# Scale search of a multi-layer kernel on eight cores: stacked halves, two 64-column passes, and an earlier build of each unit

### Which function is being tuned?

```python
wb = w.reshape(O, I // 64, 64)
amax = jnp.max(jnp.abs(wb), axis=-1, keepdims=True)
base = jnp.maximum(amax, 1e-08) / QMAX                  # QMAX = 15
for s in np.linspace(0.4, 1.0, 16):
    scale = base * s
    deq = jnp.clip(jnp.round(wb / scale), -QMAX, QMAX) * scale
    err = jnp.sum((deq - wb) ** 2, axis=-1, keepdims=True)
    best_scale = jnp.where(err < best_err, scale, best_scale)
    ...
```

### What does the change do?

The high and the low half are still made on all 128 partitions. Four transfers of 128 KB per group then copy them into a second tile, in which partitions 0 to 63 hold the high halves of 64 rows and partitions 64 to 127 the low halves of the same rows, for each of the two sets of 64 rows. The matrix of minus ones becomes 128 x 64 (two negated identities, one above the other), so that one matmul with 64 columns of weights subtracts high and low half together and writes 64 rows of PSUM. Two of them, on rows 0 to 63 and 64 to 127, stand in place of the two full ones, and the full matmul of the rounded value follows as before. The unit of the next group is built at slot 5 in place of 8, ScalarE takes its high half at slot 7 in place of 10, VectorE its low half at 8 in place of 12, and the choice of the best scale moves from slot 5 to 12. The load of a later group moves from slot 9 to 6 in the order of the transfers.

```diff
@@ -166,6 +166,7 @@
 STEP = 0.04
 FIRST = 10
 SUBNORMAL = 512.0
+ROWS = 64
 
 
 class ScaleSearch:
@@ -206,16 +207,19 @@
         self.runit = st.sbuf("ss_runit", [P, GB])
         self.best = st.sbuf("ss_best", [P, GROUPS * GB])
         self.shrink = st.sbuf("ss_shrink", [P, SHRINKS])
-        self.halves = st.sbuf("ss_halves", [P, self.UNITS, 2, GL], F16)
+        self.halves = st.sbuf("ss_halves", [P, 2, GL], F16)
+        self.stack = st.sbuf("ss_stack", [P, self.UNITS, 2, GL], F16)
         self.add = st.sbuf("ss_add", [P, SHRINKS, P], BF16)
-        self.minus = st.sbuf("ss_minus", [P, P], F16)
+        self.minus = st.sbuf("ss_minus", [P, P // 2], F16)
         self.consts = st.sem("ss_consts")
+        self.minus_ready = st.sem("ss_minus_ready")
         self.loaded = [st.sem(f"ss_loaded{k}") for k in range(2)]
         self.own = st.sem("ss_own")
         self.absolute = st.sem("ss_absolute")
         self.unit_ready = st.sem("ss_unit_ready")
         self.high_ready = st.sem("ss_high_ready")
         self.low_ready = st.sem("ss_low_ready")
+        self.stacked = st.sem("ss_stacked")
         self.rounds = st.sem("ss_rounds")
         self.differed = st.sem("ss_differed")
         self.squared = st.sem("ss_squared")
@@ -245,6 +249,15 @@
         sp.dma_start(self.wt[:, g % 2, :],
                      self.weights[:, g * self.GL:(g + 1) * self.GL]).then_inc(self.loaded[g % 2], 16)
 
+    def stack_halves(self, sp, g):
+
+        wait(sp, self.differed, 2 * SHRINKS * (g - 1))
+        for part, ready in ((0, self.high_ready), (1, self.low_ready)):
+            sp.wait_ge(ready, g + 1)
+            for row in range(2):
+                sp.dma_start(self.stack[part * ROWS:(part + 1) * ROWS, g % self.UNITS, row, :],
+                             self.halves[row * ROWS:(row + 1) * ROWS, part, :]).then_inc(self.stacked, 16)
+
     def start_sp(self, sp):
         self.load(sp, 0)
         self.load(sp, 1)
@@ -254,16 +267,18 @@
         if i == 0:
             self.load(sp, 2)
 
-        if at == 9 and g + 3 < self.GROUPS:
+        if at == 6 and g + 3 < self.GROUPS:
             self.load(sp, g + 3)
+        if at == 8 and g + 1 < self.GROUPS:
+            self.stack_halves(sp, g + 1)
 
     def start_pool(self, pool):
 
         nc = self.nc
         for s in range(SHRINKS):
             nc.gpsimd.memset(self.shrink[:, s:s + 1], self.shrinks[s])
-            nc.gpsimd.tensor_scalar(self.add[:, s, :], self.ident[:], -SUBNORMAL * (FIRST + s), None, ALU.mult)
-        nc.gpsimd.tensor_scalar(self.minus[:], self.ident[:], -1.0, None, ALU.mult).then_inc(self.consts, 1)
+            last = nc.gpsimd.tensor_scalar(self.add[:, s, :], self.ident[:], -SUBNORMAL * (FIRST + s), None, ALU.mult)
+        last.then_inc(self.consts, 1)
 
     def pool_slot(self, pool, n):
         g, s = self.tile_and_shrink(n)
@@ -280,7 +295,8 @@
         g, s = self.tile_and_shrink(n)
         if n == 0:
             pe.wait_ge(self.consts, 1)
-        pe.wait_ge(self.low_ready, g + 1)
+            pe.wait_ge(self.minus_ready, 1)
+        pe.wait_ge(self.stacked, 64 * (g + 1))
         pe.wait_ge(self.rounds, n + 1)
         for k in range(2):
             at = slice(k * 512, (k + 1) * 512)
@@ -290,9 +306,9 @@
             if bank in self.users:
                 pe.wait_ge(self.squared, self.users[bank] + 1)
             self.users[bank] = u
-            for half in range(2):
-                nc.tensor.matmul(acc, self.minus[:], self.halves[:, g % self.UNITS, half, at],
-                                 start=(half == 0), stop=False)
+            for row in range(2):
+                nc.tensor.matmul(acc[row * ROWS:(row + 1) * ROWS, :], self.minus[:],
+                                 self.stack[:, g % self.UNITS, row, at], start=True, stop=False)
             nc.tensor.matmul(acc, self.add[:, s, :], self.below[:, n % self.RING, at].bitcast(F8),
                              start=False, stop=True).then_inc(self.differed, 1)
 
@@ -303,7 +319,7 @@
 
     def take_high(self, act, g):
         act.wait_ge(self.unit_ready, g + 1)
-        self.nc.scalar.activation(self.halves[:, g % self.UNITS, 0, :], self.unit[:, g % self.UNITS, :],
+        self.nc.scalar.activation(self.halves[:, 0, :], self.unit[:, g % self.UNITS, :],
                                   ACT.Copy).then_inc(self.high_ready, 1)
 
     def start_act(self, act):
@@ -315,7 +331,7 @@
         g, at = i // SHRINKS, i % SHRINKS
         if at == 2 and 1 <= g < self.GROUPS - 1:
             self.take_absolute(act, g + 1)
-        if at == 10 and g + 1 < self.GROUPS:
+        if at == 7 and g + 1 < self.GROUPS:
             self.take_high(act, g + 1)
         n = i - self.SQUARE
         if not 0 <= n < self.STEPS:
@@ -342,13 +358,14 @@
                                 ALU.mult).then_inc(self.unit_ready, 1)
 
     def take_low(self, dve, g):
-        k = g % self.UNITS
         dve.wait_ge(self.high_ready, g + 1)
-        self.nc.vector.tensor_tensor(self.halves[:, k, 1, :], self.unit[:, k, :], self.halves[:, k, 0, :],
+        self.nc.vector.tensor_tensor(self.halves[:, 1, :], self.unit[:, g % self.UNITS, :], self.halves[:, 0, :],
                                      ALU.subtract).then_inc(self.low_ready, 1)
 
     def start_dve(self, dve):
         self.chain = Chain(dve, self.own)
+        self.nc.vector.scalar_tensor_tensor(self.minus[:], self.ident[:, 0:ROWS], -1.0, self.ident[:, ROWS:P],
+                                            ALU.mult, ALU.subtract).then_inc(self.minus_ready, 1)
         self.build_unit(dve, 0)
         self.take_low(dve, 0)
 
@@ -362,11 +379,11 @@
                                     self.blocks(self.error[:, n % self.ERRORS, :]),
                                     AX.X, ALU.add).then_inc(self.summed, 1)
         g, at = i // SHRINKS, i % SHRINKS
+        if at == 5 and g + 1 < self.GROUPS:
+            self.build_unit(dve, g + 1)
         if at == 8 and g + 1 < self.GROUPS:
-            self.build_unit(dve, g + 1)
-        if at == 12 and g + 1 < self.GROUPS:
             self.take_low(dve, g + 1)
-        if at == 5 and 1 <= g < self.GROUPS:
+        if at == 12 and 1 <= g < self.GROUPS:
             self.choose(dve, g - 1)
 
     def choose(self, dve, g):
@@ -2266,6 +2283,7 @@
                 sp.dma_start(rows[:, 0:NT, :], w["x"].rearrange("(t p) d -> p t d", p=P)).then_inc(loaded, 16)
                 sp.dma_start(rows[:, NT:NT + OT, :], w["x_own"].rearrange("(t p) d -> p t d", p=P)).then_inc(loaded, 16)
                 sp.dma_start(rows[:, NT + OT, :], w["x"][N - 1].partition_broadcast(P)).then_inc(loaded, 16)
+                search.stack_halves(sp, 0)
                 sp.wait_ge(loaded, 48)
 
             @block.gpsimd
```

### What does the profiler show before the change?

The page is one execution under the profiler, slowest core; times in us unless marked ns, Lnnn a source line. Parts: engine busy times, 40 slices in busy tenths (PEclk is TensorE's granted clock), DMA queues, the critical chain, the costliest instruction groups (busy, mean ns, idle before and its releaser), DMA issues. The chain is left out here.

```text
span 1492.2 us, 15254 instructions; the slowest of 8 cores (1473.8 to 1492.2 us)
## 1 busy us (share of the span) xinstructions
PE 1084.0 (73%) x4930; PEld 578.4 (39%) x4936; DVE 976.0 (65%) x1567; ACT 664.0 (44%) x1272; POOL 483.7 (32%) x443
## 2 busy tenths in 40 slices
PE   0568878865558778589886788983476699957547
PEld 0223343432223333248332344542463467635224
DVE  3857644576876988891976664536976678748730
ACT  1377634645634555462734444321340565523122
POOL 3421211205523444260614220004500797616200
PEclk9789968986888999795997999997688799968869
DMA  3300000005300000290000000006000331114100
GB/s 102 105 1 1 15 0 15 1 15 191 126 15 29 15 15 15 69 341 14 15 0 36 0 1 1 1 1 243 0 1 13 124 112 43 36 60 132 38 21 19
DMA packets 18881, 73.86 MB, mean 49 GB/s; under 512 B 3153, under 2 KB 4306, under 8 KB 14834
## 3 DMA queue, kind: packets, MB, share of 16 engines
q1 hardware_dynamic: 18802, 72.88, 14.6%
HBM read 72.35 MB, written 0.52 MB: 49 GB/s over the span
## 5 line engine op out<-in xcount | busy, mean ns | idle before, releaser
L273 POOL TENSOR_SCALAR ss_below<-ss_unit 128x1024 uint8<-128x1024 f32 x256 | 284.1, 1110 | 573.8 <-PE psum L296 493.3
L294 PE MATMUL psum<-ss_halves,ss_minus 128*128 128x512 f16 x1024 | 334.1, 410 | 149.1 <-ACT ss_error L326 93.2
L361 DVE TENSOR_REDUCE ss_errors<-ss_error 128x16 f32<-128x1024 f32 x256 | 298.6, 1210 | 61.6 <-ACT ss_error L326 56.6
L326 ACT ACTIVATE ss_error<-psum 128x512 f32<-128x512 f32 x512 | 279.8, 607 | 74.7 <-PE psum L296 50.0
L294 PEld LDWEIGHTS psum<-ss_halves,ss_minus 128*128 128x128 f16 x1024 | 96.2, 103 | 322.6 <-issue 237.2
L296 PE MATMUL psum<-ss_below,ss_add 128*128 128x512 fp8e4 x512 | 208.7, 408 | 0.0
L296 PEld LDWEIGHTS psum<-ss_below,ss_add 128*128 128x128 bf16 x512 | 53.2, 104 | 71.2 <-issue 18.7
L1839 ACT ACTIVATE gq_probs<-psum,gq_nmx 128x512 f32<-128x512 f32 x64 | 43.4, 683 | 51.7 <-DVE gq_nmx L1866 51.7
L159 PE MATMUL psum<-gq_k_parts,gq_queries 128*128 128x512 f16 x192 | 49.1, 395 | 20.4 <-DVE gq_k_parts L1860 16.8
L1569 POOL TENSOR_SCALAR qw_clipped<-qw_level 128x2048 bf16<-128x2048 int8 x8 | 21.0, 2627 | 124.1 <-DVE qw_level L1592 124.0
L1813 PE MATMUL psum<-gq_probs_t,gq_v_cur 128*128 128x256 f32 x256 | 60.4, 380 | 0.0
(11 more groups left out here) (388 smaller groups left out, 2074.4 us busy)
## 6 DMA issues: line engine op xcount, KB each, us to landing
ss_w<-in_w_quantised SPq DMA_DIRECT2D x16, 512.0 KB, 3.8
bf_whole<-in_d_w SPq DMA_DIRECT2D x8, 1024.0 KB, 6.5
qw_w<-in_w_quantised SPq DMA_DIRECT2D x8, 1024.0 KB, 13.2
lw_wq<-in_Wq SPq DMA_DIRECT2D x1, 4096.0 KB, 29.4
out_weights<-in_Wo SPq DMA_DIRECT2D x1, 4096.0 KB, 40.8
s_whole<-in_W0g SPq DMA_DIRECT2D x4, 1024.0 KB, 5.9
s_whole<-in_W1g SPq DMA_DIRECT2D x16, 256.0 KB, 2.7
lw_kcq<-in_w_kc_q SPq DMA_DIRECT2D x1, 3072.0 KB
```

What stands on the lines that cost most here:

```text
L273: self.nc.gpsimd.tensor_scalar(self.below[:, n % self.RING, :], self.unit[:, g % self.UNITS, :], -1.0 / (FIRST + s), QMAX, ALU.mult, ALU.a ...
L294: nc.tensor.matmul(acc, self.minus[:], self.halves[:, g % self.UNITS, half, at], start=(half == 0), stop=False)
L326: self.nc.scalar.activation(self.error[:, n % self.ERRORS, k * 512:(k + 1) * 512], self.psum[:, self.bank_of[2 * n + k], :], ACT.Square, b ...
L361: nc.vector.tensor_reduce(self.errors[:, g % 2, :, s], self.blocks(self.error[:, n % self.ERRORS, :]), AX.X, ALU.add).then_inc(self.summed, 1)
```

### How fast was the old version?

| | |
|---|---|
| time, median of 3 runs | 1549.76 us |
| lowest and highest run | 1499.77, 1564.63 us |
| profiled execution: time, span of its slowest core | 1493.94, 1492.2 us |
| spans of the eight cores | 1473.8 to 1492.2 us |
| busy share of the span: PE, DVE, ACT, POOL | 73, 65, 44, 32% |
| matmuls of L294 in 100 to 320 us, 440 to 600, 600 to 712, 760 to 945 | 171, 252, 133, 152 |
| wait of PE at L294 for ACT L326, 440 to 600 us and 640 to 945 us | 22.1, 34.6 us |
| load of a 512 KB group of weights, median from issue to landing | 3.8 us |
| loads of 4096 KB in the latent weights stage, issue to landing | 29.4, 40.8 us |
| share that the DMA engines were busy, 600 to 660 us | 0.55 |

### Faster or slower?

Run time went up by 1.5%.

| | before | after |
|---|---|---|
| time, median of the runs | 1524.76 us | 1521.22 us |
| lowest and highest run | 1490.37, 1564.63 us | 1518.56, 1524.70 us |
| ratio of comparable runs, 95% interval | | 1.0154 (1.0112 to 1.0196) |
| profiled execution: time, span of its slowest core | 1493.94, 1492.2 us | 1520.94, 1519.1 us |
| granted clock, median of the eight cores | 0.870 | 0.845 |

The change makes the kernel slower by 1.5%, about 23 us. The two medians hide it, because some runs of the kernel before were disturbed (1549.76 and 1564.63 us); the ratio leaves those out.

The account below looks back on a forecast made before the run. VectorE (1.14 us a slot) was taken to bound the dense stretch, TensorE to be busiest in the graph attention. Terms 6 + 23 + 3 - 6 = 26 us off 1500 gave 1474 us, range 1448 to 1518.

Parts of the forecast that it names:

- 32 us were forecast from the passes saved: Gains over the whole kernel: 6 us in the dense stretch, 23 us in the two attentions, 3 us in the rest.
- two passes in place of three, if pairs run at once, so 0.43 us less a slot: Search on TensorE: 64-column pairs run at once, saving 0.43 us a slot at full clock, 110 us over 256 slots.
- most of TensorE's saving is off the path, 23 us come back in the two attentions and 6 in the dense stretch: VectorE paces 440 to 600 us, leaving 6 us; graph attention's 18 and latent attention's 16 lose a third to waits.
- eight slots ahead of need: Group borders: four added 128 KB transfers a group take about 4 us and are issued eight slots before needed.
- "6 us" for copies behind the large loads: Latent weights stage: copies queued behind loads of 29 to 41 us hold TensorE, partly hidden in the stage's wait; 6 us lost.
- building sooner moves work and adds none: Search slots: building the next group's unit earlier moves VectorE's work and adds none; no separate size given.
- The strongest way to the slower side: Pairs run serially, saving nothing; copies behind large loads hold TensorE some 30 us at two borders: 1532 us; slower, chance 0.09.

Follow-up runs that it names:

- the fastest kernel of all: The changed kernel with all search passes 64 columns wide and the twelfth group neither copied nor waited for: 1473.98 us, ratio 0.9881 to the kernel before.

### Why was the prediction wrong?

**Main cause.** The forecast was 26 us less; the kernel became 1.5% slower (1.0112 to 1.0196), about 23 us. The main cause is the copies that stack the halves, which TensorE has to wait for at borders between two groups: 23.5 us at one border, some 9 in the broadcast layer and 1 each in the two attentions. With the copies and the wait for them left out from the third group on (the kernel then subtracts the halves of earlier groups) and all else as in the changed kernel, the ratio was 0.9980 (0.9946 to 1.0014), 26 us less. The sum, each part from the ratio of one run to that of the next: the new order of slots alone 7 us less, the mixed column widths about 4 us more (7 to 8 by the mean over all cores), the copies 26 us more. The largest single piece is the twelfth group: its four 128 KB copies were issued behind 13.8 MB of loads for the latent weights, landed up to 34 us after their issue (2.4 us in the median of all), and held TensorE 23.5 us. With this one group uncopied the ratio was 1.0082, 11 us less; in the version with 64-column passes only, the same edit took 22.6 us off.

Of the 49 us between forecast and outcome, though, the larger part is a gain that did not come: 32 us were forecast from the passes saved, and the next step is why there were none.

**The step "two passes in place of three, if pairs run at once, so 0.43 us less a slot" failed.** The pairs do run at once: both end within 0.41 us. What the step left out is the passage between widths. In the evidence used, sets of four 32-column matmuls that started every 0.22 us, every neighbour was of the same width. Here each bank goes from a 64-column pair to a 128-column pass and back, the weight load does not start while the passes before stream, and each start comes 0.32 to 0.34 us after the last in place of 0.215. A bank took 0.66 us at full clock where it had taken 0.65; only at the lower clock did it take less, 1.11 us in place of 1.28. And the price of the switch could be read in the trace of before, on either side of the very sets that the forecast used:

```profile
512.43 0.38 PE L296 MATMUL psum<-ss_below,ss_add 128*128 128x512 fp8e4 x1
...
514.26 0.39 PE L938 MATMUL psum<-bf_d_low,bf_hidden_parts 128*32 128x512 bf16 x4
...
514.58 0.61 PE L294 MATMUL psum<-ss_halves,ss_minus 128*128 128x512 f16 x2
```

The first set of four starts at 512.74, 0.31 us after the full pass before it, and the next full pass 0.32 us after the last set; from set to set it was 0.22.

With the third pass cut into two of 64 columns as well, loads were hidden again and a bank took 0.43 us, and the time fell by 12 thousandths against the changed kernel. The Trainium skill, in TensorEngine Tiling (Array Packing), Key Properties, says: "Changing tiling mode (not just tile) drains the TensorE". The traces agree, and give it a price here: about 0.11 us at each switch at full clock.

**The step "most of TensorE's saving is off the path, 23 us come back in the two attentions and 6 in the dense stretch" could not show itself, since there was no saving at full clock. Where there was one, with 64 columns in all passes, some 17 of these 29 us came back.** Against full passes in the same order of slots, the graph attention went from 262.0 to 257.1 us, and, with the copies in both, the latent part from 320.4 to 311.6 and the broadcast layer, where VectorE sets the pace, from 284.2 to 281.3. That is 14 us of the 23 and 3 of the 6; two profiled executions can differ by 3 us in a stage, so this is a rough sum. The lower granted clock (0.829 in place of 0.85 to 0.87) is in these numbers, and for the graph attention the copies too.

**The step "eight slots ahead of need" failed.** It counted in slot numbers, but the engines do not stand at the same slot. TensorE runs ahead of VectorE's sums, by what the five error tiles and the PSUM banks allow, and VectorE makes the low half only at its own slot 8. At one border the low half was done at 571.87 us and TensorE was there at 573.44: 1.6 us of lead, where a copy needs 2.4. The last copy was issued by 573.0, and TensorE went on at 574.79 after 1.35 us of waiting. Between 470 and 636 us eight such waits add up to 9.2 us, and the broadcast layer took 288.7 us with the copies and 282.6 without.

**The term "6 us" for copies behind the large loads was mis-sized.** The hazard was named, but taken as mostly hidden in the stage's own wait for the same loads. TensorE stood still 23.5 us and then still had the rest of the slots before the first product of the stage: that came 69 us after the end of the broadcast layer, and 46 with this group uncopied. Only 3 us came back later. The Trainium skill, in DMA: Bandwidth & Descriptors, Queues, rings and completion order, says that each DMA engine consumes its descriptors in ring order. The trace agrees: the last of the loads ahead of the copies landed at 681.2 us, and TensorE's wait for the copies ended at 685.43.

**The step "building sooner moves work and adds none" held and was undersold.** The new order alone gave 0.9952 (0.9937 to 0.9967), 7 us less.

**The strongest way to the slower side** was told as pairs one after the other with nothing saved, plus stalls at two borders of the large loads, 1532 us. The outcome was of that kind, with another mechanism for the first half (the pairs do run at once, the switch of width eats the gain) and one border in place of two. It was given too little weight: the top of the range, 1518 us, lay 3 us under the median of 1521.22. The outcome did lie within 2%, which had the highest chance, 0.51, but on the other side of zero, so that is luck and says nothing for the mechanism.

**What is not the cause.** The granted clock fell with the mixed widths, from 0.870 to 0.845, but it was 0.846 also without copies, 26 us faster, and 0.832 in the fastest kernel of all. What part it has in the 4 to 8 us that the mixed widths cost was not separated. The new order of slots is not the cause either: it gained 7 us.

**What stays open.** With full passes and copies that nobody reads, the ratio was 1.0217, 27 thousandths above the same kernel without them, where the changed kernel is only 17 above its own without copies. Six of its eight cores were granted 0.74 to 0.77 in a stretch of the graph attention where the other two had 0.89 and 0.90, and its waits for copies there are 1.1 us at most. What set the clock low was not tried, and on that chip some cores of the kernel before were low too. No run issues the copies ahead of the large loads or from another queue, so that the stall could be avoided by that is not shown.

### What carries over to other kernels?

In this kernel, cutting a matmul into column groups that run side by side paid only where its neighbours on TensorE had the same width. Look for the gap between a weight load and the start before it, and try cutting all passes or none. A transfer put between two engines that used to hand over in place must be counted from the moment the producer is really done, not from slot numbers, with the consumer as far ahead as its buffers allow. And before a small transfer becomes something an engine waits for, look at what else is issued ahead of it in the same queue: one group of sixteen carried the largest single loss.

### What did the runs show of the hardware?

- A switch between 64-column and 128-column matmuls (512 columns streamed) costs about 0.11 us at full clock: starts 0.32 to 0.34 us apart in place of 0.215. At the lower clock starts were 0.54 to 0.57 us apart in place of 0.43. Between 128-column passes and sets of four 32-column matmuls it was 0.31 and 0.32 us. Within one width, 64 columns too, weight loads are hidden and a pair starts every 0.215 us.
- The granted clock was 0.870 with full passes, 0.845 with mixed ones and 0.829 with 64 columns only, where the search kept TensorE busy 543, 462 and 499 us, and the last was faster than the mixed kernel by 12 thousandths all the same.
- A 128 KB copy within the core's memory landed 2.4 us after its issue in the median of 64, and up to 34 us after it behind 13.8 MB of loads that had been issued 10 to 14 us earlier.
